# A three-layer graph network on one core: eight places for the first pass's results, and the short block five blocks later

## What was changed

The first pass gets eight staging places in place of six. The two new ones are the last two of the five places of `raw`, which the first pass does not use otherwise. Every bank then has a place of its own in each chunk, and a copy waits for the store of the chunk before it. The loads that first use these two places of `raw` in the h1 phase wait for their last stores. In the first chunk, the short block's tile and its LayerNorm come after the block at index 15 of the order, not after index 10; in the other chunks they stay at 10.

```diff
-STAGES = 6
+STAGES = 8
...
-            if n == 10:
+            if n == (15 if c == 0 else 10):
                 t = tile("tail")
...
     def stage(s):
-        return (stage_a, stage_b)[s // 3][:, s % 3, :]
+
+        return (stage_a, stage_b, raw[:, RAW - 2:RAW, :])[s // 3][:, s % 3, :]
...
                 if j.raw_freed is not None:
                     sp.wait_ge(lo_done, j.raw_freed)
+                elif r >= RAW - 2:
+                    sp.wait_ge(stage_stored[r - RAW + STAGES], 16 * CHUNKS)
                 if j.kind == "h1":
                     need = columns_chunk(j.block) + 1
                     if need > seen["p1"]:
                         for s in range(STAGES):
-                            sp.wait_ge(stage_stored[s], 16 * stage_uses(s, need))
+                            sp.wait_ge(stage_stored[s], 16 * need)
...
-                            if i >= STAGES:
-                                act.wait_ge(stage_stored[s], 16 * (i // STAGES))
+                            if c > 0:
+                                act.wait_ge(stage_stored[s], 16 * c)
...
-                    if i >= STAGES:
-                        dve.wait_ge(stage_stored[s], 16 * (i // STAGES))
+                    if c > 0:
+                        dve.wait_ge(stage_stored[s], 16 * c)
                     dve.wait_ge(group_done, i + 1)
```

More of the change, by code:

```diff
@@ L748, in within @@
         return slice(START[c], START[c] + WIDTH[c])
-    def stage_uses(s, chunks):
-        return len([i for i in range(8 * chunks) if i % STAGES == s])
     with ExitStack() as ctx:
@@ L1405, in _ @@
                         for s in range(STAGES):
-                            dve.wait_ge(stage_stored[s], 16 * stage_uses(s, CHUNKS))
+                            dve.wait_ge(stage_stored[s], 16 * CHUNKS)
                     if turn >= PAIR_BUFS and side == 0:
```

## The computation

```python
def _gc(x, adj, W, b):
    return adj @ (x @ W) + b

# x: 2708 x 512, adj: 2708 x 2708, W1: 512 x 1024, W2: 1024 x 1024, W3: 1024 x 512, all float32
h = jnp.maximum(_layernorm(x, axis=-1), 0.0)
h = jax.nn.relu(_gc(h, adj, W1, b1))
h = jax.nn.relu(_gc(h, adj, W2, b2))
return x + _gc(h, adj, W3, b3)
```

## Where the time went without the edit

| What | Before |
|---|---|
| median time of three runs | 1590.8 us |
| time of the profiled execution | 1589.66 us |
| span of the profiled execution | 1587.7 us |
| TensorE matmuls busy | 1578.5 us (99%) |
| VectorE busy | 870.4 us (55%) |
| ScalarE busy | 612.7 us (39%) |
| TensorE busy in 0 to 40 us, 40 to 80 us | 37.28 us, 39.36 us |
| VectorE busy in 40 to 80 us, 80 to 120 us | 38.54 us, 32.63 us |
| TensorE busy in 80 to 240 us, in 240 to 280 us | all of it, 39.08 us |
| TensorE busy in 280 to 440 us | all of it |
| granted TensorE clock | 1.0 throughout |
| raw<-P, 256 KB: issue to landing, median | 4.0 us |

### Profiler output for the unedited kernel

One profiled execution on the slowest core, in us unless ns is written; L12 is line 12 of the kernel. 1 busy time (PEld: TensorE's weight loads), 2 busy tenths in 40 slices (PEclk: granted clock), 3 DMA queues, 4 the chain that ended last, 5 costly groups with the idle time before them and its releaser, 6 DMA issues.

```text
span 1587.7 us, 20930 instructions
## 1 busy us (share of the span) xinstructions
PE 1578.5 (99%) x7674; PEld 1360.1 (86%) x7674; DVE 870.4 (55%) x1361; ACT 612.7 (39%) x1076; POOL 460.6 (29%) x417
## 2 busy tenths in 40 slices
PE   9999999999999999999999999999999999999999
PEld 7888889988889898989898989888898888888898
DVE  8983433256544444434564446574565538766856
ACT  5442222233433332323333333443455436444444
POOL 5863544436655000000000015344402314301302
PEclk9999999999999999999999999999999999999999
DMA  6966657645567554445455568884644337887866
GB/s 238 334 211 219 220 178 219 192 135 164 176 216 234 160 152 145 140 121 149 139 167 167 173 194 272 278 302 138 206 124 129 93 93 216 244 246 221 252 195 191
DMA packets 196627, 303.35 MB, mean 191 GB/s; under 512 B 22632, under 2 KB 92608, under 8 KB 196524
## 3 DMA queue, kind: packets, MB, share of 16 engines
q1 hardware_dynamic: 162268, 223.12, 47.1%
q0 software_dynamic: 12224, 43.16, 8.2%
q10 hardware_dynamic: 22032, 35.74, 6.4%
HBM read 219.44 MB, written 82.50 MB: 190 GB/s over the span
## 4 chain that ended last, share of the span: by engine, by line
PE 91%; DVE 5%; DMA 3%; ACT 1%; issue 0%; ACTq 0%; SPq 0%; DVEq 0%
PE ps L1741 30%; PE ps L1742 30%; PE ps L1743 30%; DMA raw<-TS 1%; DVE slots L1358 1%; PE ps L1834 1%; DVE still L1340 1%; DVE ring L1370 1%; DVE stats L1288 0%; DMA raw<-adjT 0%; DMA raw<-W 0%; DMA P<-stage_b 0%; DMA raw<-W2S 0%; PE ps L1779 0%; ACT ring L1139 0%
## 5 line engine op out<-in xcount | busy, mean ns | idle before, releaser
L1370 DVE TENSOR_TENSOR ring<-raw,ring 128x512 fp32r<-128x512 f32 (+1 forms) x562 | 405.4, 733 | 421.8 <-ACT ring L1139 419.1
L1139 ACT CAST ring<-raw 128x512 fp32r<-128x512 f32 (+1 forms) x562 | 322.9, 580 | 554.0 <-PE ps L1743 463.4
L1741 PE MATMUL ps<-slots,still 128*128 128x512 f32 (+1 forms) x504 | 184.0, 365 | 2.8 <-DVE slots L1358 1.4
L1742 PE MATMUL ps<-slots,still 128*128 128x512 f32 (+1 forms) x504 | 183.6, 364 | 0.0
L1743 PE MATMUL ps<-slots,still 128*128 128x512 f32 (+1 forms) x504 | 183.6, 364 | 0.0
L1741 PE MATMUL ps<-ring,even 128*128 128x512 f32 (+1 forms) x480 | 174.3, 363 | 0.0
L1742 PE MATMUL ps<-ring,even 128*128 128x512 f32 (+1 forms) x480 | 174.3, 363 | 0.0
L1743 PE MATMUL ps<-ring,even 128*128 128x512 f32 (+1 forms) x480 | 174.3, 363 | 0.0
L1597 POOL DMA_DIRECT2D prep<-P x40 | 26.5, 663 | 463.7 <-DMA P<-U 434.3
L1741 PE MATMUL ps<-ring,S 128*128 128x512 f32 (+1 forms) x420 | 153.0, 364 | 0.8 <-DVE ring L1370 0.8
L1743 PE MATMUL ps<-ring,S 128*128 128x512 f32 (+1 forms) x420 | 152.8, 364 | 0.0
(11 more groups left out here) (162 smaller groups left out, 2894.3 us busy)
## 6 DMA issues: line engine op xcount, KB each, us to landing
raw<-TS SPq DMA_DIRECT2D x160, 256.0 KB, 2.9
raw<-adjT SPq DMA_DIRECT2D x138, 256.0 KB, 3.1
raw<-adjT SPq DMA_DIRECT2D x41, 512.0 KB, 4.7
TS<-made SPq DMA_DIRECT2D x20, 1024.0 KB, 6.6
raw<-TS SPq DMA_DIRECT2D x80, 165.0 KB, 2.4
raw<-HS SPq DMA_DIRECT2D x50, 256.0 KB, 2.7
raw<-P SPq DMA_DIRECT2D x45, 256.0 KB, 4.0
raw<-adjT SPq DMA_DIRECT2D x68, 165.0 KB, 2.6
```

The lines of the kernel that those rows point to most:

```text
L1139: act.copy(hi, src).then_inc(hi_done, 1)
L1370: dve.tensor_tensor(lo, src, hi.bitcast(F32), ALU.subtract).then_inc(lo_done, 1)
L1741: pe.matmul(out, st_hi, mv_hi, start=start, stop=False)
L1742: pe.matmul(out, st_hi, mv_lo, start=False, stop=False)
```

## Measured

The kernel needs nearly the same time, 0.21% less.

The changed kernel took 1586.15 us, the median of 20 runs (1583.27 to 1588.98), and the kernel before, on the same chips, 1589.38 us (20 runs, 1585.18 to 1593.27). The ratio is 0.9979, with a 95% interval of 0.9972 to 0.9986: 3.3 us less, between 2.2 and 4.5. The profiled execution of after took 1587.94 us and has a span of 1586.1 us, where the one of before had 1589.66 and 1587.7. So the two traces lie only 1.6 us apart, half of the measured gain.

A forecast was written before the change was run, and what follows sets the result against it. The prediction took TensorE to bound the kernel, so only its idle time could be won back. Its terms summed as 1590.8 - 0.6 - 0.7 = 1589.5 us, with a range from 1588.0 to 1591.2.

The forecast's parts named there:

- TensorE bounds the kernel, and only its idle time can be won: Whole kernel: TensorE's matmuls are busy 1578.5 of 1587.7 us; most of the 9.2 us left lie in start and end, untouched.
- The gain at the twelfth block, put at 0.6 us: First column chunk, 68.7 us: moving the short block readies the twelfth to fifteenth blocks about 5 us sooner, removing TensorE's 0.6 us wait.
- No new wait behind the sixteenth block, where the short block now stands: First chunk: the seventeenth block is ready at about 93.5 us as before, and TensorE asks for it at 95.4.
- The gain at the second chunk's end, put at 0.7 us: Before the third chunk, 245 us: the copy no longer waits for a store; ScalarE's cast moves from 243.52 to about 242.85.
- The loads of the h1 phase wait for the last stores, at no cost: Start of h1 phase: the fourth tile is ready 12.2 us in, and TensorE asks at about 16.3 us, so no cost.
- The sum: Whole kernel: 1590.8 us less 0.6 at the twelfth block and 0.7 at the second chunk's end gives 1589.5 us.

## Afterwards

### Why the prediction was wrong

The forecast was 1589.5 us, between 1588.0 and 1591.2; measured were 1586.15 us, 3.3 us less than before. The main cause of the 3.3 us: in the old order, with the short block behind the eleventh block of the first chunk, VectorE is late for the twelfth block, in two of three traces by 2.1 us and not by the 0.6 us of the one trace known, and behind that wait the granted clock of TensorE falls in some executions. Moving the short block's tile and LayerNorm behind the sixteenth block (the new order) removed both at the twelfth block: none of the four traces with the tile or both moved has a wait or a fall of the clock there, and the largest wait at the new place is 1.0 us. With the move alone the kernel took 1586.93 us, ratio 0.9978 (0.9968 to 0.9987); with the eight places alone 1589.19 us, ratio 0.9996 (0.9986 to 1.0006).

- **TensorE bounds the kernel, and only its idle time can be won: right, but for the clock (below).** TensorE idles some 9 us in all. With two VectorE operations added in front of the twelfth block the kernel was 6.2 us slower; with one taken away it was 2.2 us faster (ratio 0.9986, 0.9975 to 0.9996). So VectorE's lateness there passes to the end.

- **The gain at the twelfth block, put at 0.6 us: the step that failed.** The forecast took TensorE's wait for the twelfth block in one trace as the kernel's. The same kernel traced again waited 2.09 us there, and with only the places changed 2.15 us. The three average 1.6 us. The reason is on VectorE. Its subtraction for a block of x (L1340) takes about 0.74 or about 1.78 us, and one for a full block of adj (L1358) from 1.2 to 2.3 us, as GpSimd's subtractions overlap them or not. In the first trace the eleventh block's two took 1.21 and 0.74 us, because GpSimd was waiting for a store until 57.84 us:

```profile
56.47 1.21 DVE L1358 TENSOR_TENSOR slots<-raw,slots 128x1024 fp32r<-128x1024 f32 x1
57.60 0.74 DVE L1340 SCALAR_TENSOR_TENSOR still<-xin,spread,still 128x512 fp32r<-128x512 f32 x1
57.84 1.65 POOL L1547 TENSOR_TENSOR made<-raw 128x512 f32<-128x512 f32 x1 [3.73 <-DMA TS<-made]
...
66.94 1.77 DVE L1340 SCALAR_TENSOR_TENSOR still<-xin,spread,still 128x512 fp32r<-128x512 f32 x1
```

  and in the second trace of the same kernel GpSimd was at work:

```profile
55.50 1.30 POOL L1547 TENSOR_TENSOR made<-raw 128x512 f32<-128x512 f32 x1 [2.48 <-DMA TS<-made]
...
56.58 1.30 DVE L1358 TENSOR_TENSOR slots<-raw,slots 128x1024 fp32r<-128x1024 f32 x1
56.75 2.27 POOL L1549 TENSOR_TENSOR made<-raw 128x512 f32<-128x512 f32 x1
57.80 1.78 DVE L1340 SCALAR_TENSOR_TENSOR still<-xin,spread,still 128x512 fp32r<-128x512 f32 x1
...
68.30 1.75 DVE L1340 SCALAR_TENSOR_TENSOR still<-xin,spread,still 128x512 fp32r<-128x512 f32 x1
```

  (timelines of VectorE and GpSimd: start us, us, instruction, idle before). The last row of each is the subtraction that the twelfth block waits for: it ends at 68.71 us in the first trace and at 70.05 in the second. Both sides pay: GpSimd's operation of 1.3 us takes 2.27 where it meets VectorE's. The Trainium skill, page "SBUF — State Buffer", section "SBUF: two separate sides", states that VectorE with two SBUF inputs and GpSimd take turns on one pair of ports, that the one that starts first holds it for the whole instruction, and that the other is blocked. By that rule the operation that comes second is lengthened by what is left of the first. These rows agree to about 0.2 us: VectorE's operation of 56.58 us ends at 57.88, GpSimd's, begun at 56.75, ends 1.14 us after that, and VectorE's next 0.56 us later still, against 1.3 and 0.74 us alone.

- **The clock: not in the prediction.** With eight places and the old order, behind the wait of 2.15 us the granted clock was 0.50 (1.2 GHz) for 3 us and more, and the matmuls of that stretch started every 0.43 in place of 0.23 us, which cost about 1.6 us. In the second trace of the kernel before, behind a wait of 2.09 us, it stayed at 1.00. So at this length of the wait it happens in some executions and not in others. The Trainium skill, page "TensorE: Matmul & The Clock Gate", section "What's actually happening", says that the half clock is the idle state and that activity releases it; the trace with eight places agrees, as the fall comes behind a wait and ends while matmuls run. The mean clock of every execution bears on how often:

| Kernels | executions | mean clock 1.000 | mean clock 0.999 or less |
|---|---|---|---|
| kernel before, sets of the experiments | 52 | 26, mean 1588.9 us | 26, mean 1591.4 us |
| eight places, old order | 11 | 4, mean 1588.9 us | 7, mean 1590.6 us |
| tile or tile and LayerNorm moved (four sets) | 46 | 46, mean 1586.5 us | none |
| two operations more | 5 | none | 5, mean 1596.1 us |

  A fall after the last matmul lowers the mean too and costs nothing: the second trace of before has one, with the granted clock at 0.66 from 1584 to 1588 us and no matmul there. So 26 is no count of costly falls, and the table only bounds the clock's part of the gain: the 52 executions average 1590.1 us, the half of them with a mean of 1.000 average 1588.9, 1.3 us less, and longer waits in the other half may be in that difference too. The larger part, some 2.3 us between 1588.9 and 1586.5, is there with a mean of 1.000 on both sides.

- **No new wait behind the sixteenth block, where the short block now stands: wrong, though the wait there is smaller than the old one.** The seventeenth block was to be ready at 93.5 us and asked for at 95.4. It was asked for at 95.2, and ready at 96.2 us in the trace of the change, with a wait of 1.0 us; with the move alone the wait was 0.5 us, and in the second trace of the changed kernel and with only the tile moved there was none. The forecast had carried VectorE's durations of one trace over: three cuts of x between 20 and 93 us were short in it (0.74 us), none in the trace of the change. For the same reason the twelfth block, forecast about 5 us sooner, was ready at 66.5 in place of 68.7 us there. The average of 0.4 us over those four is still 1.2 us less than the 1.6 us at the old place.

- **The gain at the second chunk's end, put at 0.7 us: mis-sized.** The forecast said that with a place of its own the last copy need not wait for a store. The copy did not: it started 0.50 us after the start of the last matmul in place of 1.41 us, and the three traces with eight places have no wait there. But in the five traces with six places the wait was 0.9, 0, 0, 0.05 and 0.6 us, on average 0.3 us. The places alone measured 0.9996 (0.9986 to 1.0006), between 2.2 us less and 1.0 us more, so even the 0.3 us is not shown. Nor do the traces show it: the third chunk took 78.6 us on average in the three with eight places, 78.0 in the five with six, since the pace of its matmuls differs too (last section).

- **The loads of the h1 phase wait for the last stores, at no cost: right.** TensorE is busy in all of 320 to 360 us in the trace of the change.

- **The sum.** The forecast began from 1590.8 us, the median of three runs, where 20 runs have 1589.38: that alone puts the forecast 1.4 us too high. The gain of 1.3 us was 2 us too small.

What stays open: the second chunk's first matmul starts at 125.1, 126.5 and 128.2 us in the three traces of the old order and at 125.4, 124.1, 125.0 and 124.3 us in the four with the tile or both moved, 1.9 us earlier on average. So the traces show 1.9 of the 3.3 us where the move acts. The waits (1.6 less 0.4, and 0.3 at the chunk's end) and the clock's at most 1.3 us add up to at most 2.8 us. That lies within the interval (2.2 to 4.5), but three or four traces a side do not settle how long the wait is on average, nor how often the clock falls: the run with two operations more, less their 4.43 us, would be a fourth trace of the old order with a wait of only 0.7 us. Nor do the runs tell whether eight places gain anything.

### What to carry to other kernels

A wait of TensorE behind an engine that has no slack in that stretch is a draw from a spread: before pricing its removal, look at how much the durations of the operations in front of it vary within the trace (here 0.74 and 1.78 us for the same subtraction) and price it with the long ones. Work that must be done but is not needed soon belongs behind the point where the feeding engine is latest, and a wait of 2 us in a dense stretch should be priced with a possible fall of the clock behind it (here behind one wait of two). Judge a gain of a few us by many runs and the parts alone, as two traces here differed by half of it.

### What the runs showed of the hardware

The pace of matmuls in the third column chunk (330 columns) has two values at the same granted clock of 1.00, with TensorE busy throughout. The stretch of 250 to 310 us, first in the trace of before, then in the second trace of the same kernel:

```profile
250.00:310.00 60.00, 60.00 (x393) 60.00 (x392) 16.15 (x18) 13.31 (x18) 29.93 (x28) 1.00 0.72 212
```

```profile
250.00:310.00 60.00, 60.00 (x402) 60.00 (x401) 19.51 (x18) 13.34 (x18) 29.55 (x28) 1.00 0.74 214
```

That is 60 / 393 = 0.153 us against 60 / 402 = 0.149 us a matmul, some 1.7 us over the 504 of the chunk. It is also why the two traces of the kernel before end 0.1 us apart: the second starts its third chunk 1.3 us later (242.5 against 241.2 us), but takes 77.0 us for it in place of 79.6, of which 0.9 us is the wait. The slow pace stood in all three traces with eight places, in the first of the kernel before and with two operations more; the fast one stood in the second trace of the kernel before, with the move alone and with only the tile moved. That is three of three with eight places against two of five with six, so that eight places bring the slow pace is neither shown nor ruled out. The times show no loss with eight places (1585.39 us for both against 1586.93 us for the move alone), and the scatter between executions of one kernel is 8 us. The cause of the two paces is open.
